# Key bias seeded in PSUM, w_o and xb on ScalarE, and TensorE's program as a loop

## The diff under test

ps_proj is filled with the key bias by ScalarE (seed_bias) ahead of each projection, whose matmuls accumulate on it with start=False; eight transposes of the identity write ps_proj once at the start. kx falls away, and VectorE's transposes read ps_proj. output_weights and residual_input move from GpSimd to ScalarE, and there from step e-1 to step e; w_down and w_up have two buffers instead of three. ScalarE's seed_bias(0) stands ahead of the first demodulation root. TensorE's program becomes step 0, a loop of three passes over two steps each, and the last two steps; in the loop it waits for values computed from the loop's register. out_ready starts at OUT_FIRST = 2, so store_out and the other waits on it count from there. The load of xT still waits for xb_ready of element e-2.

```diff
+class Batch:
+
+
+    def __init__(self, pair, offset):
+        self.pair, self.offset = pair, offset
+
+    def __add__(self, n):
+        return Batch(self.pair, self.offset + n)
+
+    def __mod__(self, n):
+        return self.offset % n
+
+    def __ge__(self, n):
+        return self.offset >= n
+
+
 def after(e, per_batch, k=0):
 
+    if isinstance(e, Batch):
+        return e.pair * (2 * per_batch) + (e.offset * per_batch + k)
     return e * per_batch + k
...
-def dma_done(e, slots, per_batch=1):
-
-    return 16 * per_batch * (e // slots + 1)
+def dma_done(e, per_batch=1):
+
+    if isinstance(e, Batch):
+        return e.pair * (16 * per_batch) + 16 * per_batch * (e.offset // 2 + 1)
+    return 16 * per_batch * (e // 2 + 1)
...
+            def set_written_bits():
+
+                for b in range(NB):
+                    for t in range(4):
+                        last = nc.tensor.matmul(ps_proj[:, b, t * P:(t + 1) * P], ident[:, :], ident[:, :],
+                                                is_transpose=True, start=(t == 0), stop=(t == 3), skip_group_check=True)
+                last.then_inc(bits_set, 1)
...
-                if e >= 1:
-                    pe.wait_ge(kx_ready, after(e - 1, 2, b + 1))
+                pe.wait_ge(bias_ready, after(e, 1, 1))
                 for u in range(NU):
                     t = b * NU + u
                     for k in range(KC):
                         last = nc.tensor.matmul(ps_proj[:, b, u * F:(u + 1) * F], xT[e % 2][:, k, t * P:(t + 1) * P],
-                                                w_k[e % 2][:, k, :], start=(k == 0), stop=(k == KC - 1))
+                                                w_k[e % 2][:, k, :], start=False, stop=(k == KC - 1), skip_group_check=True)
                 last.then_inc(proj_mm, 1)
 
             def scores(e):
...
+            set_written_bits()
...
+            def step(e, first=False, last=False):
+                if not last:
                     scores(e)
-                if e >= 1:
-                    output_projection(e - 1)
-                if e < B:
+                if not first:
+                    output_projection(e + -1)
+                if not last:
                     transpose_probs(e)
-                if e + 1 < B:
+                if isinstance(e, Batch) or e + 1 < B:
                     project(e + 1, 0)
-                if e < B:
+                if not last:
                     attend(e)
-                if e + 1 < B:
+                if isinstance(e, Batch) or e + 1 < B:
                     project(e + 1, 1)
-                if e >= 1:
-                    adapter_down(e - 1)
-                if e < B:
+                if not first:
+                    adapter_down(e + -1)
+                if not last:
                     transpose_att(e)
-                if e >= 1:
-                    adapter_up(e - 1)
+                if not first:
+                    adapter_up(e + -1)
+
+            step(0, first=True)
+            with pe.Fori(0, (B - 2) // 2) as pair:
+                for offset in (1, 2):
+                    step(Batch(pair, offset))
+            step(B - 1)
+            step(B, last=True)
...
+                act.wait_ge(rows_ready, 2)
+                nc.scalar.activation(warm_table[:, :], eps_bias[:, 0:1], ACT.Exp).then_inc(out_ready, OUT_FIRST)
+
+            def seed_bias(e):
+
+                if e >= 1:
+                    act.wait_ge(val_ready, after(e - 1, 2, 2))
+                    act.wait_ge(keyT_ready, after(e - 1, 2, 2))
+                else:
+                    act.wait_ge(k_bias_in, 16)
+                    act.wait_ge(bits_set, 1)
+                nc.scalar.activation(ps_proj[:, :, :].rearrange("p b (u f) -> p (b u) f", u=NU),
+                                     k_bias[:, :].unsqueeze(1).to_broadcast([P, TILES, F]), ACT.Copy).then_inc(bias_ready, 1)
...
+            def output_weights(e):
+
+                if e == 0:
+                    act.wait_ge(style_ready, 2)
+                if e >= 2:
+                    act.wait_ge(oproj_mm, after(e - 2, 2, 2))
+                for k in range(KC):
+                    last = nc.scalar.activation(w_o[e % 2][:, k, :], wT[:, 1, k, :], ACT.Copy, scale=style[:, 1, k, e:e + 1])
+                last.then_inc(wo_ready, 1)
+
+            def residual_input(e):
+
+                act.wait_ge(x_in[e % 2], dma_done(e))
+                if e >= 2:
+                    act.wait_ge(x1_ready, after(e - 2, 2, 2))
+                for m in range(KC):
+                    last = nc.scalar.activation(xb[e % 2][:, m, :], xT[e % 2][:, m, :], ACT.Identity, bias=o_bias[:, m:m + 1])
+                last.then_inc(xb_ready, 1)
...
+            seed_bias(0)
             demodulation_root(0)
             demodulation_root(1)
-
             nc.scalar.activation(warm_table[:, :], eps_bias[:, 0:1], ACT.Exp)
             condition_rows()
             act.wait_ge(masks_ready, 1)
             act.wait_ge(keys_zero, 1)
             spread_keys(0, 0)
             spread_keys(0, 1)
+            seed_bias(1)
             for e in range(B + 1):
                 if e < B:
                     exponentials(e, 0)
...
                     place_probs(e, 1)
                 if e + 1 < B:
                     spread_keys(e + 1, 0)
+                if e < B:
+                    output_weights(e)
+                    residual_input(e)
                 if e >= 1:
                     hidden(e - 1)
                 if e + 1 < B:
                     spread_keys(e + 1, 1)
                 if e < B:
                     evacuate_attT(e)
+                if e + 2 < B:
+                    seed_bias(e + 2)
...
             place_queries(0, 0)
             place_queries(0, 1)
-            residual_input(0)
-            output_weights(0)
             for e in range(B):
                 adapter_weights(e)
                 if e + 1 < B:
-                    residual_input(e + 1)
-                    output_weights(e + 1)
                     place_queries(e + 1, 0)
                     place_queries(e + 1, 1)
...
-                nc.vector.tensor_tensor(kx[:, b].rearrange("p u h d -> p u (h d)"),
-                                        ps_proj[:, b, :].rearrange("p (u f) -> p u f", u=NU),
-                                        k_bias[:, :].unsqueeze(1).to_broadcast([P, NU, F]), ALU.add).then_inc(kx_ready, 1)
-                dve.wait_ge(kx_ready, after(e, 2, b + 1))
                 if e >= 1:
 
                     dve.wait_ge(key_q_ready, after(e - 1, 2, b + 1))
                     dve.wait_ge(key_k_ready, after(e - 1, 2, b + 1))
                 nc.vector.transpose(keyT[:, b].rearrange("p r h -> p h r"),
-                                    kx[:, b].rearrange("p u h d -> p h u d")).then_inc(keyT_ready, 1)
+                                    ps_proj[:, b, :].rearrange("p (u h d) -> p h u d", u=NU, h=H)).then_inc(keyT_ready, 1)
 
             def values(e):
 
...
                     dve.wait_ge(val_k_placed, 16 * NA * e)
                 for u in range(NU):
                     nc.vector.transpose(val[:, u].rearrange("p r d -> p d r"),
-                                        kx[:, :, u].rearrange("p b j d -> p d b j")).then_inc(val_ready, 1)
+                                        ps_proj[:, :, u * F:(u + 1) * F].rearrange("p b (j d) -> p d b j", d=D)).then_inc(val_ready, 1)
...
```

More of the change, by code:

```diff
@@ L89, in build @@
         w_o = [sb(f"w_o{i}", KC, F) for i in range(2)]
-        w_down = [sb(f"w_down{i}", KC, HID) for i in range(3)]
-        w_up = [sb(f"w_up{i}", F) for i in range(3)]
+        w_down = [sb(f"w_down{i}", KC, HID) for i in range(2)]
+        w_up = [sb(f"w_up{i}", F) for i in range(2)]
         out_sb = [sb(f"out_sb{i}", NT, KC, TOK) for i in range(2)]
-        kx = sb("kx", NB, NU, H, D)
         keyT = sb("keyT", NB, NR, H)
@@ L133, in build @@
         style_mm = sem("style_mm")
+        bits_set = sem("bits_set")
         cond_mm = sem("cond_mm")
@@ L150, in build @@
         adapter_ready = sem("adapter_ready")
-        kx_ready = sem("kx_ready")
+        bias_ready = sem("bias_ready")
         proj_mm = sem("proj_mm")
@@ L173, in build @@
         out_ready = sem("out_ready")
+        OUT_FIRST = 2
         block = ctx.enter_context(nc.Block())
@@ L208, in store_out @@
                 for t in range(NT):
-                    sp.wait_ge(out_ready, after(e, 2, t + 1))
+                    sp.wait_ge(out_ready, after(e, 2, OUT_FIRST + t + 1))
                     sp.dma_start(out[e][:, t], out_sb[e % 2][:, t]).then_inc(out_free[e % 2], 16)
@@ L274, in project @@
             def project(e, b):
-                pe.wait_ge(x_in[e % 2], dma_done(e, 2))
+                pe.wait_ge(x_in[e % 2], dma_done(e))
                 pe.wait_ge(wk_ready, after(e, 1, 1))
-                if e >= 1:
-                    pe.wait_ge(kx_ready, after(e - 1, 2, b + 1))
+                pe.wait_ge(bias_ready, after(e, 1, 1))
                 for u in range(NU):
@@ L292, in scores @@
```

(63 more changed lines are left out.)

## The computation

```python
# x (8, 512, 256); s (8, 128); 16 heads of 16
def modulated_linear(x, s, aff_w, aff_b, w, b):
    style = s @ aff_w.T + aff_b
    w_mod = w[None] * style[:, None, :]
    demod = rsqrt(sum(w_mod * w_mod, axis=2) + 1e-8)
    return einsum('bni,boi->bno', x, w_mod * demod[:, :, None]) + b

kx = modulated_linear(x, s, k_aff_w, k_aff_b, k_w, k_b).reshape(8, 512, 16, 16)
q = k = v = kx
scores = einsum('bnhd,bnjd->bnhj', q, k) / sqrt(16)     # the 16 heads of one token
out = einsum('bnhj,bnjd->bnhd', softmax(scores), v)
x = x + modulated_linear(out, s, o_aff_w, o_aff_b, o_w, o_b)

dg, db, ug, ub = s @ down_gamma, s @ down_beta, s @ up_gamma, s @ up_beta
act  = relu(x @ (down_project * dg + db))               # 256 -> 64, per batch element
up   = act @ (up_project * ug + ub)                     # 64 -> 256
return x + (up + x)
```

## The kernel as it stood

| | |
|---|---|
| Time, median of 3 runs (lowest to highest) | 178.81 us (176.96 to 178.97) |
| The profiled execution: its own time, its span | 178.27 us, 176.5 us |
| Busy: PE, DVE, ACT, POOL | 141.2, 138.3, 87.0, 101.2 us |
| Busy from 80 to 100 us: PE, DVE, ACT, POOL | 17.59, 18.47, 10.89, 13.26 us |
| Granted TensorE clock, mean | 0.968 |
| probs L436 ACT, 128x512, mean of one | 630 ns |
| hid L468 ACT, 128x256, one | 0.38 us |
| k_bias load, from issue to landing | 6.9 us |
| First demodulation root L423, in the chain that ended last | begins at 7.88 us |

### Its profile

One profiled execution on the slowest core, in us unless ns is written; L12 is line 12 of the kernel. 1 busy time (PEld: TensorE's weight loads), 2 busy tenths in 40 slices (PEclk: granted clock), 3 DMA queues, 4 the chain that ended last, 5 costly groups with the idle time before them and its releaser, 6 DMA issues.

```text
span 176.5 us, 5836 instructions
## 1 busy us (share of the span) xinstructions
PE 141.2 (80%) x2534; PEld 99.9 (57%) x2534; DVE 138.3 (78%) x191; ACT 87.0 (49%) x146; POOL 101.2 (57%) x105
## 2 busy tenths in 40 slices
PE   0899276974998699969969899869797998688960
PEld 0897165854475558645756567546665685445630
DVE  0244746599498999999979999999799999977332
ACT  3321866248156646654654565356626663842300
POOL 8800999739088647955693649473938294800000
PEclk9999967898899999999999999999999999999998
DMA  5910098004700069008700591059104300440113
GB/s 172 352 42 0 13 279 241 30 4 88 254 4 6 2 143 292 36 4 216 247 2 4 121 315 32 4 134 295 37 4 106 136 6 0 93 149 4 58 65 119
DMA packets 6906, 18.10 MB, mean 103 GB/s; under 512 B 1113, under 2 KB 1241, under 8 KB 6881
## 3 DMA queue, kind: packets, MB, share of 16 engines
q1 hardware_dynamic: 6448, 16.69, 32.1%
q10 hardware_dynamic: 432, 1.05, 1.7%
HBM read 9.31 MB, written 4.22 MB: 77 GB/s over the span
## 4 chain that ended last, share of the span: by engine, by line
PE 41%; DVE 26%; issue 13%; ACT 8%; POOL 8%; DMA 2%; DVEq 0%; POOLq 0%
PE ps_att L348 10%; PE ps_proj L283 10%; POOL key_q L546 6%; DVE att_n L660 5%; ACT key_k L456 5%; PE ps_att L325 5%; PE ps_scores L309 4%; PE ps_scores L298 4%; DVE keyT L607 3%; DVE kx L599 3%; DVE row_max L622 3%; DVE out_sb L682 2%; DVE val L615 2%; DMA style_sb<-in_style 2%; PE ps_adapter L375 2%
## 5 line engine op out<-in xcount | busy, mean ns | idle before, releaser
L456 ACT ACTIVATE key_k<-keyT 32x512 f32<-32x512 f32 x64 | 40.2, 627 | 26.7 <-DVE keyT L607 26.2
L546 POOL TENSOR_TENSOR key_q<-keyT,bit_mask 128x512 f32<-128x512 f32 x32 | 34.3, 1096 | 28.0 <-DVE keyT L607 23.3
L537 POOL TENSOR_SCALAR xb<-xT,adapter_sb 128x512 f32<-128x512 f32 x16 | 24.9, 1567 | 23.5 <-DVE x1T L673 23.5
L283 PE MATMUL ps_proj<-w_k,xT 128*128 128x256 f32 x128 | 33.9, 413 | 0.0
L298 PE MATMUL ps_scores<-key_k,key_q 128*32 128x64 f32 x1024 | 19.5, 233 | 14.7 <-POOL key_q L546 10.9
L348 PE MATMUL ps_att<-attT,w_o 128*128 128x512 f32 x64 | 30.5, 620 | 0.2
L283 PEld LDWEIGHTS ps_proj<-w_k,xT 128*128 128x128 f32 x128 | 25.4, 208 | 4.0
L298 PEld LDWEIGHTS ps_scores<-key_k,key_q 128*32 128x32 f32 x1024 | 17.0, 118 | 18.3 <-POOL key_q L546 15.2
L444 ACT ACTIVATE probsT<-ps_scores,bit_mask 128x512 f32<-128x512 f32 x32 | 19.4, 688 | 9.2 <-PE ps_scores L309 9.2
L325 PE MATMUL ps_att<-val_k,probsT 128*32 128x64 f32 x1024 | 16.8, 220 | 4.5 <-issue 3.5
L348 PEld LDWEIGHTS ps_att<-attT,w_o 128*128 128x128 f32 x64 | 12.0, 198 | 13.5 <-issue 13.3
(11 more groups left out here) (56 smaller groups left out, 162.2 us busy)
## 6 DMA issues: line engine op xcount, KB each, us to landing
xT<-in_x SPq DMA_DIRECT2D x8, 512.0 KB, 5.4
val_k<-val SPq DMA_DIRECT2D x32, 128.0 KB, 2.4
out<-out_sb SPq DMA_DIRECT2D x16, 256.0 KB, 2.5
row_bc<-batch_rows SPq DMA_DIRECT2D x8, 448.0 KB, 5.0
adapter_sb<-in_adapter ACTq DMA_DIRECT2D x1, 513.0 KB, 8.5
wT<-in_wT ACTq DMA_DIRECT2D x2, 256.0 KB, 4.6
style_sb<-in_style SPq DMA_DIRECT2D x1, 262.0 KB, 3.5
k_bias<-in_k_b SPq DMA_DIRECT2D x1, 128.0 KB, 6.9
```

Source lines behind the costliest of these rows:

```text
L283: last = nc.tensor.matmul(ps_proj[:, b, u * F:(u + 1) * F], xT[e % 2][:, k, t * P:(t + 1) * P], w_k[e % 2][:, k, :], start=(k == 0), stop= ...
L456: last = nc.scalar.activation(key_k[part, b, :, a, :], keyT[part, b], ACT.Copy)
L537: last = nc.gpsimd.tensor_scalar(xb[e % 2][:, m, :], xT[e % 2][:, m, :], o_bias[:, m:m + 1], None, ALU.add)
L546: last = nc.gpsimd.tensor_tensor(key_q[:, b, :, u, :], keyT[:, b], bit_mask[:, u:u + 1].unsqueeze(2).to_broadcast([P, NR, H]), ALU.mult)
```

## Measured

The edit cost 11.7% of the run time.

| | before | after |
|---|---|---|
| Time, median of 4 runs (lowest to highest) | 178.78 us (176.96 to 178.97) | 199.68 us (198.78 to 202.32) |
| Ratio to before, 95% interval | | 1.1175 (1.1086 to 1.1263) |
| Span of the profiled execution | 176.5 us | 196.9 us |

What follows compares the result with a forecast made beforehand. VectorE set the pace at 18.2 us a step, TensorE close behind; afterwards a cycle through the late row load would bind. Five periods +11, the first +2, opening +2, last steps -1.4, loop about nothing: 192 us, range 183 to 201.

Steps and rivals of the forecast that it cites:

- the queue's order turns xb's move into a stall of VectorE: SyncE queue: xT load waits for xb, row load behind it lands at 98.5 us, while w_k wants it at 95.6.
- ScalarE has the time for its new work: ScalarE in each step: about 3.2 us of work (w_o 2 x 0.38, xb 2 x 0.63, seed about 1.15) fits.
- the step, 18.1 us before, could fall to 16.8 us without the stall: VectorE's steady step: without the two kx additions of 0.68 us it falls from 18.2 to 16.8 us, if nothing else moved.
- The step of the cycle: Steady step, from xb through row load, w_k, softmax, projection and spread_keys back to xb: about 20.4 us instead of 18.2.
- handovers: Passing work between the operations of the cycle, included in its total of about 20.4 us.
- The first stalled step: First of the longer periods, with the late start of load 2: +2 us.
- The opening: Kernel start: +2 us, as the seed waits for k_bias (6.9 us to land) ahead of the demodulation root begun at 7.9.
- The last steps: End of the kernel, steps without w_k: -1.4 us.
- the loop on TensorE costs about nothing: TensorE's looped program: about nothing, as TensorE has slack once VectorE waits.
- the forecast +11: Middle of the kernel: five periods of about 20.4 us instead of 18.2 add 11 us together.

## Afterwards

### Why the prediction was right in its mechanism and short in its sum

The prediction was 192 us, range 183 to 201, slower; the kernel took 199.68 us, against 178.78 before. The main cause of the slowdown is the place of the row load in the SyncE queue, behind a load that now goes out late. xb of batch e is now made in the middle of step e; the queue's load of xT for batch e+2 waits for it (85.2 us in all, 0.2 us before), the row load is issued behind it in program order, and VectorE, whose w_k needs the rows at the end of the same step, waits 27.0 us for them in six steps.

- **That the queue's order turns xb's move into a stall of VectorE** was right, and runs show it from three sides. With the row load put ahead of the xT load and nothing else changed, the kernel took 173.06 us, in one run. With xb made one step ahead it took 171.93 us, 4% less than the kernel before. With the loads of the kernel before held back to the same point of ScalarE's work and nothing else of the change in it, that kernel took 196.81 us instead of 178.26 (ratio 1.09, where the whole change has 1.12). The Trainium skill ("DMA: Bandwidth & Descriptors", section "Anatomy of one DMA — SWDGE (gpsimd) path"), in a section on GpSimd's transfers, says that DMA engines do not wait on semaphores: the wait is made on the issuing sequencer, before the transfer is handed over. The trace of SyncE's queue agrees: the queue itself stands at the wait for xb, and the row load, whose own conditions were met, is issued 0.43 us after xT, at 105.12 us.
- **That ScalarE has the time for its new work** was right: in the kernel with xb one step ahead it is busy for 15.9 of 20 us, and a step takes 16.2 us. The work itself, forecast at 3.2 us a step, takes 3.3 (w_o 0.91, xb 1.32, the seed 1.03). **That the step, 18.1 us before, could fall to 16.8 us without the stall** counted only the two kx additions. It fell to 16.2 us in both kernels without the stall. VectorE's att_n, which the forecast left as it was, takes 0.8 us less a step there; that it makes the difference wasn't tried.
- **The step of the cycle, forecast at 20.4 us, with 2.2 us lost in each of five,** is where the sum failed. The five steps took 104.8 us (row_max from 49.35 to 154.12 us): 19.45 us the first, 21.3 each of the other four, where the same four had taken 18.1 before. So these four lost 3.2 us each. Two errors lie under this. The forecast took the probability transposes at 1.1 us and the projection at 1.9 us, at full clock. But in these four steps the new stall leaves TensorE idle for 3.0 to 3.5 us, and behind it the granted clock is 0.50, the lower level of 1.2 GHz, for about 3 us: the transposes take up to 1.97 us, the projection 2.2 to 3.4. In the first of the five it is idle for 2.73 us, and the clock stays at 1.00. With TensorE kept busy through the wait by matmuls that the result doesn't use, the clock stays at 1.00, each of the steps takes 19.2 to 19.5 us (19.35 on average, row_max from 51.28 to 148.03 us) and the kernel 191.21 us. The clock is worth about 2 us of each step in which it falls and about 8 us of the whole. The Trainium skill ("TensorE: Matmul & The Clock Gate", section "HAM oscillation — how this bites in real kernels") describes waits for DMA between bursts of matmuls, behind each of which the next burst starts at the throttled clock. The trace agrees in the main, with the clock at 0.50 from 116 to 119 us behind the idle time from 112.2 to 115.2; here the burst's first 0.8 us still ran at 0.97, while behind the idle times of 3.2 to 3.5 us it was low from the burst's start, and the transposes took 1.97 us. The second error is the other way: at full clock the chain is 19.35 us and not 20.4, as w_k holds it up for about 0.8 us, not 1.25 (its two halves take 0.88), and the load for 5.1 to 5.3 us from xb's end to w_k's start, not 5.4, and as the 0.4 us added for handovers hardly appear.
- **The first stalled step, forecast at +2 us,** came to +4.8: from the first row_max of step 0 to that of step 1 it is 23.4 us, against 18.6. The row load issued at 41.47 us is in the chain with 7.07 us, where about 5.4 were taken; that is 1.7 of the 2.8 us missed. The five later row loads have 4.7 to 5.2 us in the chain. Why the first is slower, and where the last 1.1 us of this step come from, stays open. The clock has little part in it: it is low in this step before as well, and transposes and projection take 4.5 us before and 4.4 us after.
- **The opening, forecast at +2 us,** came to +2.3 at the first row_max, but not for the reason given alone. The forecast had ScalarE wait for k_bias ahead of the first demodulation root. That seed ended at 9.66 us. TensorE's eight new writes of ps_proj (1.95 us) stand ahead of its demodulation sums; these ended at 9.78 us, and the root follows at 9.82 us instead of 7.88. Of these 1.9 us, 0.35 belong to neither: the style load, which TensorE's first matmuls wait for, let them start at 4.60 us instead of 4.25. Seed and writes would each have delayed the root by nearly as much alone; that is read from the two ends and wasn't tried.
- **The last steps, forecast at -1.4 us without w_k,** came to +1.9 (42.8 us from the row_max at 154.12 us to the end, before 40.85 us from 135.65). The next step did shrink, from 16.8 to 16.2 us, but the end grew by 2.6 us, 0.9 us of it between the row_max and the probability transposes, and the rest, 1.7 us, is about as long as a pause of 1.75 us of TensorE in the middle of its attention matmuls, which the trace puts to issue; before, the only such pause of these last matmuls was 0.62 us, in adapter_down. The kernel with xb one step ahead and TensorE's steps unrolled has a pause of 1.54 us at the same place, so it isn't the loop's; its cause stays open.
- **That the loop on TensorE costs about nothing** was right as far as the runs can tell, also where TensorE has little slack (busy for 19.2 of 20 us): with xb one step ahead the kernel took 171.93 us looped (170.16 to 172.76) and 171.83 unrolled (170.51 to 173.95).

In spans, +2.3, +4.8, +11.4 for the five steps (before 93.4 us, with a slow first one) and +1.9 make the 20.4 us from 176.5 to 196.9. That the five steps came out near the forecast +11 is luck: the last four lost 3.2 us each and not 2.2, as the clock costs more than the overlong chain had to spare, and the first of the five lost nothing, but was 1.3 us shorter than the slow one before (20.8 us). What was missing from the total is in the first stalled step and in the last ones.

### What to carry to other kernels

When an operation moves to another engine, look up who waits for its result, DMA queues above all: a queue issues in program order, so one late condition delays every transfer behind it, also those whose own conditions are met. Put ahead what is needed soon and is ready: the two loads exchanged took this kernel from 199.68 to 173.06 us. And where a stall leaves TensorE idle, as it did here for 3.0 to 3.5 us of most steps, ask what the matmuls behind it take at the lower clock; here that was 2.0 us of such a step, some 8 of the 20.9 us.

### What the runs showed of the hardware

VectorE's busy time fell by 19.7 us, of which kx is only 10.9. att_n went from 1,209 to 761 ns each (7.1 us) and w_k from 675 to 482 ns (2.3 us), both of them with two tensors in SBUF as sources, while GpSimd's busy time fell from 101.2 to 58.5 us. In the kernel with xb one step ahead w_k runs beside GpSimd's adapter weights again and takes 727 ns. att_n stays at 793 ns there: before, it ran beside GpSimd's key_q (in one step both began at 72.31 us, and att_n's two operations took 3.03 us), while there key_q ends at 90.73 us, soon after att_n has begun at 90.33 us, and the two take 1.55 us. Before, and in the changed kernel:

```profile
L660 DVE TENSOR_TENSOR att_n<-att,inv_tok 128x512 f32<-128x512 f32 x16 | 18.7, 1209 | 0.3
```

```profile
L703 DVE TENSOR_TENSOR att_n<-att,inv_tok 128x512 f32<-128x512 f32 x16 | 11.6, 761 | 0.3
```

The Trainium skill ("SBUF — State Buffer", section "SBUF: two separate sides") has VectorE, in an operation with two SBUF inputs, and GpSimd, in one that reads SBUF, share a pair of ports that one of them holds for a whole instruction. The slower rows of VectorE beside GpSimd agree with a shared port; that one is shut out entirely, these spans don't show. VectorE's transposes took nearly the same with PSUM as their source: keyT takes 1,063 ns instead of 1,055, val 1,021 instead of 1,041. And ScalarE's seed of 1024 elements per partition in PSUM took 1.03 us, less than the 1.37 us that the two kx additions of 512 took on VectorE.
